# An attention layer pair on eight cores: second feed-forward layer natural, residuals added by VectorE, key and query weights in two loads, new orders

### What does this kernel compute?

```python
# per batch element: x [112, 256], ctx [375, 256]; 16 heads of 16 channels
def _forward(tgt, src, ...):
    x = _layernorm(tgt, ln1_g, ln1_b)
    q, k, v = (_heads(t) for t in jnp.split(x @ sa_wqkv, 3, axis=-1))
    wei = jnp.einsum('bhtd,bhsd->bhts', q, k) * scale
    wei = jnp.where(causal[None, None], wei, NEG_INF)
    wei = jnp.where(tgt_padding_mask[:, None, None, :], NEG_INF, wei)
    wei = jax.nn.softmax(wei, axis=-1)
    result = tgt + _merge(jnp.einsum('bhts,bhsd->bhtd', wei, v)) @ sa_wproj + sa_bproj
    xq = _layernorm(result, ln2_g, ln2_b)
    xs = _layernorm(src, ln2_g, ln2_b)
    k2, v2 = (_heads(t) for t in jnp.split(xs @ ed_wkv, 2, axis=-1))
    q2 = _heads(xq @ ed_wq)
    wei2 = jax.nn.softmax(jnp.einsum('bhtd,bhjd->bhtj', q2, k2) * scale, axis=-1)
    result = result + _merge(jnp.einsum('bhtj,bhjd->bhtd', wei2, v2)) @ ed_wproj + ed_bproj
    h = jax.nn.relu(_layernorm(tgt, ln3_g, ln3_b) @ ff_w1 + ff_b1)      # 256 -> 1024
    return result + (h @ ff_w2 + ff_b2)                                # 1024 -> 256
# then one head of width 256 over the same ctx:
q = x @ Wq.T + bq; k = y @ Wk.T + bk; v = y @ Wv.T + bv
scores = jnp.where(mask == 0, NEG, q @ k.T)
out = softmax(scores) @ v + x
```

### What does the change do?

The second feed-forward layer is computed with rows on partitions: eight products of 256 columns (`ffn_d 0` to `ffn_d 7`) accumulate in one bank, VectorE adds the residual (`pre2`), and two transposes (`pre_T`) bring the sum to the transposed form. The self-attention's residual with its bias, `xb`, is no longer added by an identity product (`sa_xb`) but by VectorE, into `res`; ScalarE's copy of `res` goes. The weights of keys and queries are two tensors with a load each. The loads of yT and wkT move from ScalarE's queue to SyncE's, whose order is new. The three lists of steps are new, banks included. The products that write the mask into the score banks (`sa_hide`) are the same. In `warm 1 4 @2` the first number is the count of products and the second is not used.

```diff
 PE_ORDER = steps("""
-    warm 6 @0, warm 3 @1, cols @2, warm 8 @3, pad @4, x_T 0 @5, x_T 1 @6, k 1 @7, q 1 @0, q 0 @1, k 0 @3,
-    sa_hide 1 @2, sa_hide 3 @5, sa_hide 2 @6, sa_hide 0 @4, sa_s, k1 1 @7, k1 0 @1, v @0, sa_t 3 @3, sa_t 1 @4,
...
-    sa_pv 2 @4, sa_pv 3, sa_pv 1, k2 1 @5, sa_xb @3, sa_R 1 @6, v2 1 @0, sa_half, sa_proj, v2 2 @1, ffn_up 3 @2,
-    ffn_up 7 @6, v2 0 @4, ln2_T 0 @0, ln2_T 1 @7, ffn_up 5 @1, q2 0 @6, ffn_up 4 @0, ffn_up 6 @7, x_s 0 0 @4,
...
-    x_pv 0 2, x_pv 2 1, x_pv 1 0, x_pv 2 2, x_pv 1 1, x_pv 1 2, x_pv 3 0, x_pv 3 1, x_pv 3 2, x_half @1, x_proj,
-    q1 0 @2, q1 1 @5, l1_r2 @3, l1_s @7, v1 2 @0, v1 1 @6, l1_t 0 @1, l1_t 1 @2, l1_out 0 @5, l1_out 1 @0, warm 2 @7
+    warm 1 1 @0, cols @1, warm 1 4 @2, warm 1 7 @3, warm 1 5 @4, pad @5, x_T 0 @6, x_T 1 @7, sa_hide 3 @0, k 0 @2,
+    sa_hide 0 @3, sa_hide 2 @4, k 1 @1, q 0 @5, q 1 @6, sa_hide 1 @7, sa_s, k1 0 @2, k1 1 @5, sa_t 3 @1, v @6,
...
+    ffn_up 2 @6, sa_R 1 @2, sa_pv 0 @5, sa_pv 2 @1, sa_pv 3, sa_pv 1, ffn_up 1 @0, ffn_up 4 @7, sa_half @4, sa_proj,
+    v2 1 @5, v2 0 @6, k2 0 @3, ln2_T 0 @2, ln2_T 1 @0, v2 2 @1, q2 0 @4, q2 1 @2, ffn_up 5 @0, x_s 1 0 @5,
...
+    x_pv 1 2, x_pv 3 0, x_pv 3 1, x_pv 3 2, pre_T 1 @4, x_half @7, x_proj, v1 1 @2, q1 0 @0, q1 1 @1, l1_s @5,
+    l1_r2 @3, warm 1 2 @6, v1 2 @4, v1 0 @7, l1_t 0 @0, l1_t 1 @1, l1_out 0 @6, l1_out 1 @5
...
 DVE_ORDER = steps("""
-    identb, x_stats, padb, cols, x_hat, x_T 1, pad, y_stats, sa_max 0, sa_max 3, sa_max 1, sa_sub 0, sa_sub 1,
+    x_stats, identb, padb, cols, x_hat, pad, x_T 0, y_stats, q 1, sa_max 3, sa_max 1, sa_max 0, sa_sub 0, sa_max 2,
...
             load("x", x_in[:, :], x)
-            load_weight("wqk", wqk, wqk_d)
+            load_weight("wk", wk, wk_d)
             load_weight("y", y_in, y)
+            load_weight("wq", wq, wq_d)
+            load_weight("yT", yT, yT_d)
+            load_weight("wkT", wkT, wkT_d)
             load_weight("wv", wv, wv_d)
+            load_weight("w1", w1, w1_d)
+            load_weight("wproj", wproj, wproj_d)
             load_weight("wkv2", wkv2, wkv2_d)
             load("rows", brow[:, :, :].rearrange("p n c -> p (n c)"), rows.to_broadcast([T, 2 * C]))
-            load_weight("wproj", wproj, wproj_d)
-            load_weight("w1", w1, w1_d)
+            load_weight("w2", w2, w2_d)
...
-            act.dma_start(wkT[:, :, :].rearrange("p c n -> p (c n)"), wkT_d).then_inc(loaded["wkT"], 16)
-            act.dma_start(yT[:, :, :].rearrange("p c n -> p (c n)"), yT_d).then_inc(loaded["yT"], 16)
...
-                if kind == "res":
-                    act.wait_ge(rhat_set, 1)
-                    act.copy(res[:, :], tile("sa_xb")[0:T, 0:C]).then_inc(emptied[BANK["sa_xb"]], 1)
...
+                if kind == "pre2":
+                    t = tile("ffn_d 0")
+                    after(dve, "sa_half")
+                    dve.tensor_tensor(pre2[:, :], t[0:T, 0:C], res[:, :], ALU.add).then_inc(emptied[BANK["ffn_d 0"]], 1)
...
                 if kind == "ln2_stats":
-                    layer_stats("ln2", [tile("sa_xb")[0:T, 0:C]], T, 1)
+                    t = tile("sa_half")[0:T, 0:C]
+                    dve.wait_ge(xb_set, 1)
+                    dve.tensor_tensor(res[:, :], t, xb[:, :], ALU.add).then_inc(emptied[BANK["sa_half"]], 1)
+                    after(dve, "sa_half")
+                    layer_stats("ln2", [res[:, :]], T, 1)
...
-                if kind == "sa_xb":
-                    t = into(s)
-                    pe.wait_ge(xb_set, 1)
-                    mm(t[0:T, 0:C], identf[0:T, 0:T], xb[:, :], start=True, stop=False)
...
-                if kind == "ffn_dn":
-                    t = into(s)
-                    pe.wait_ge(loaded["w2"], 16)
-                    for f in range(FC):
-                        after(pe, f"ffn_up {f}")
-                        mm(t[:, 0:T], w2[:, f, P * n:P * n + P], hT[:, f, :], start=(f == 0), stop=False)
-                    after(pe, "sa_xb")
-                    mm(t[:, 0:T], res[:, P * n:P * n + P], identf[0:T, 0:T], start=False, stop=True)\
-                        .then_inc(filled[BANK[s]], 1)
+                if kind == "ffn_d":
+                    if n == 0:
+                        into(s)
+                    pe.wait_ge(loaded["w2"], 16)
+                    after(pe, f"ffn_up {n}")
+                    last = mm(of_bank("ffn_d 0")[0:T, 0:C], hT[:, n, :], w2[:, n, :], start=(n == 0), stop=(n == FC - 1))
+                    if n == FC - 1:
+                        last.then_inc(filled[BANK["ffn_d 0"]], 1)
+                if kind == "pre_T":
+                    t = into(s)
+                    after(pe, "ffn_d 0")
+                    tr(t[:, 0:T], pre2[:, P * n:P * n + P], identf[0:T, 0:T]).then_inc(filled[BANK[s]], 1)
```

More of the change, by code:

```diff
@@ L46 @@
 PE_ORDER = steps("""
-    warm 6 @0, warm 3 @1, cols @2, warm 8 @3, pad @4, x_T 0 @5, x_T 1 @6, k 1 @7, q 1 @0, q 0 @1, k 0 @3,
-    sa_hide 1 @2, sa_hide 3 @5, sa_hide 2 @6, sa_hide 0 @4, sa_s, k1 1 @7, k1 0 @1, v @0, sa_t 3 @3, sa_t 1 @4,
-    sa_t 0 @5, sa_t 2 @2, y_T 0 @7, y_T 1 @6, ffn_up 0 @3, ffn_up 1 @5, ffn_up 2 @0, k2 0 @7, sa_R 0 @6, sa_pv 0 @2,
-    sa_pv 2 @4, sa_pv 3, sa_pv 1, k2 1 @5, sa_xb @3, sa_R 1 @6, v2 1 @0, sa_half, sa_proj, v2 2 @1, ffn_up 3 @2,
-    ffn_up 7 @6, v2 0 @4, ln2_T 0 @0, ln2_T 1 @7, ffn_up 5 @1, q2 0 @6, ffn_up 4 @0, ffn_up 6 @7, x_s 0 0 @4,
@@ L57 @@
-    q1 0 @2, q1 1 @5, l1_r2 @3, l1_s @7, v1 2 @0, v1 1 @6, l1_t 0 @1, l1_t 1 @2, l1_out 0 @5, l1_out 1 @0, warm 2 @7
+    warm 1 1 @0, cols @1, warm 1 4 @2, warm 1 7 @3, warm 1 5 @4, pad @5, x_T 0 @6, x_T 1 @7, sa_hide 3 @0, k 0 @2,
+    sa_hide 0 @3, sa_hide 2 @4, k 1 @1, q 0 @5, q 1 @6, sa_hide 1 @7, sa_s, k1 0 @2, k1 1 @5, sa_t 3 @1, v @6,
+    y_T 0 @0, y_T 1 @3, sa_t 0 @7, ffn_up 3 @4, sa_t 2 @6, ffn_up 7 @2, ffn_up 0 @3, sa_t 1 @7, k2 1 @4, sa_R 0 @0,
+    ffn_up 2 @6, sa_R 1 @2, sa_pv 0 @5, sa_pv 2 @1, sa_pv 3, sa_pv 1, ffn_up 1 @0, ffn_up 4 @7, sa_half @4, sa_proj,
@@ new lines @@
+    v2 1 @5, v2 0 @6, k2 0 @3, ln2_T 0 @2, ln2_T 1 @0, v2 2 @1, q2 0 @4, q2 1 @2, ffn_up 5 @0, x_s 1 0 @5,
+    x_s 1 1 @6, x_s 2 2 @3, x_s 2 3 @7, x_s 2 0 @4, x_s 0 1 @2, ffn_up 6 @0, ffn_d 0 @1, ffn_d 1, ffn_d 2,
+    x_s 1 2 @0, x_s 0 3 @5, x_s 2 1 @7, ffn_d 3, ffn_d 4, x_s 0 2 @2, x_s 0 0 @4, x_s 1 3 @6, x_s 3 1 @3, ffn_d 5,
+    ffn_d 6, x_s 3 0 @7, x_s 3 2 @5, x_s 3 3 @0, x_t 2 0 @6, ffn_d 7, x_t 1 2 @3, x_t 1 1 @4, x_t 2 2 @2,
+    x_t 0 0 @6, pre_T 0 @1, x_t 2 1 @7, x_t 0 1 @0, x_t 1 0 @3, x_t 3 2 @1, x_t 3 1 @5, x_t 0 2 @4, x_R 0 @6,
@@ L58 @@
+    x_R 1 @3, x_t 3 0 @0, x_pv 0 0 @5, x_pv 2 0 @6, x_pv 0 1, x_pv 2 1, x_pv 0 2, x_pv 1 0, x_pv 1 1, x_pv 2 2,
+    x_pv 1 2, x_pv 3 0, x_pv 3 1, x_pv 3 2, pre_T 1 @4, x_half @7, x_proj, v1 1 @2, q1 0 @0, q1 1 @1, l1_s @5,
+    l1_r2 @3, warm 1 2 @6, v1 2 @4, v1 0 @7, l1_t 0 @0, l1_t 1 @1, l1_out 0 @6, l1_out 1 @5
     """)
 ACT_ORDER = steps("""
-    x_T 0, k 1, q 0, q 1, k 0, sa_exps 3, sa_exp 1, k1 1, sa_exp 0, sa_exp 2, sa_t 3, sa_t 0, v, y_T 0, sa_t 2,
-    sa_R 0, ffn_up 2, sa_R 1, v2 1, v2 2, ln2_T 0, v2 0, ffn_up 5, q2 0, ffn_up 4, ffn_up 6, res, q2 1, x_exp 0 1,
@@ L62 @@
-    x_exp 0 0, x_exp 0 3, x_exp 0 2, x_exp 1 3, x_exp 1 2, ffn_dn 0, x_exp 1 0, x_t 0 1, x_exp 1 1, x_exp 2 2,
-    x_exp 2 3, x_exp 2 0, x_exp 2 1, ffn_dn 1, x_exp 3 3, x_exp 3 1, x_exp 3 0, x_exp 3 2, x_t 1 2, x_t 2 2,
-    x_t 3 2, x_t 1 1, x_t 3 0, x_R 0, l1_exp, v1 0, l1_t 0
+    x_T 1, k 0, q 0, k 1, sa_exps 3, sa_exp 0, sa_exp 1, v, sa_exp 2, y_T 1, sa_t 0, y_T 0, sa_t 2, ffn_up 7, k1 1,
+    sa_t 3, sa_R 0, sa_t 1, k2 1, ffn_up 2, ffn_up 1, ln2_T 1, v2 1, v2 0, ffn_up 4, q2 0, x_exp 1 0, x_exp 2 3,
@@ L65 @@
+    x_exp 0 1, x_exp 2 0, x_exp 1 1, x_exp 2 2, x_exp 2 1, x_exp 0 3, x_exp 1 2, x_exp 1 3, x_exp 3 1, x_exp 0 0,
+    x_exp 0 2, x_exp 3 0, x_exp 3 3, x_t 1 2, x_exp 3 2, x_t 1 1, x_t 1 0, x_t 0 1, x_t 3 1, x_R 0, x_t 2 1,
+    x_t 3 0, x_t 3 2, l1_exp, v1 2, v1 1, l1_t 0
     """)
 DVE_ORDER = steps("""
-    identb, x_stats, padb, cols, x_hat, x_T 1, pad, y_stats, sa_max 0, sa_max 3, sa_max 1, sa_sub 0, sa_sub 1,
-    sa_max 2, sa_sub 2, sa_sum 1, sa_sum 0, y_T 1, sa_rec 0, sa_t 1, ffn_up 1, sa_sum 2, ffn_up 0, k1 0, sa_rec 1,
@@ new lines @@
+    sa_sub 1, sa_sub 2, sa_sum 1, k1 0, ffn_up 3, sa_sum 0, sa_sum 2, sa_rec 0, sa_rec 1, sa_mul 0, ffn_up 0,
+    sa_R 1, sa_mul 1, ln2_stats, ln2_hat, ln2_T 0, k2 0, q2 1, ffn_up 5, v2 2, x_max 1 0, x_max 2 3, x_max 0 1,
+    ffn_up 6, x_max 2 0, x_max 1 1, x_max 2 2, x_max 2 1, x_max 0 3, x_max 1 2, x_max 1 3, x_max 3 1, x_max 0 0,
+    x_max 0 2, x_max 3 0, x_max 3 3, x_t 2 0, pre2, x_max 3 2, pre_T 0, x_rec 0, x_t 0 0, x_rec 1, x_t 0 2, x_t 2 2,
+    x_mul 0, x_R 1, x_mul 1, pre_T 1, r2, q1 0, q1 1, l1_max, v1 0, l1_r2, l1_rec, l1_t 1, l1_out 0, l1_out 1
@@ L116, in build_program @@
     rows = given("rows", [1, 2 * C])
-    wqk_d = given("wqk", [P, CC * 2 * C])
+    wk_d = given("wk", [P, CC * C])
+    wq_d = given("wq", [P, CC * C])
     wv_d = given("wv", [P, CC * C])
```

(48 more changed lines are left out.)

### What does the profiler show before the change?

One profiled execution on the slowest core, in us unless ns is written; L12 is line 12 of the kernel. 1 busy time (PEld: TensorE's weight loads), 2 busy tenths in 40 slices (PEclk: granted clock), 3 DMA queues, 4 the chain that ended last, 5 costly groups with the idle time before them and its releaser, 6 DMA issues.

```text
span 59.7 us, 1403 instructions; the slowest of 8 cores (58.8 to 59.7 us)
## 1 busy us (share of the span) xinstructions
PE 54.5 (91%) x474; PEld 40.1 (67%) x474; DVE 36.2 (61%) x96; ACT 27.5 (46%) x89; POOL 10.7 (18%) x30
## 2 busy tenths in 40 slices
PE   2999978999999999999999999999999996997770
PEld 0333328685679866789795595996988985774630
DVE  1864027629992995195673795977988232457440
ACT  0260026604999330122464999796997400006200
POOL 4913000289950000006700000000000000000000
PEclk9999999999999999999999999999999999999999
DMA  0689989999999987100000000000000000000011
GB/s 0 108 60 294 273 281 322 362 248 333 355 368 342 298 265 250 69 5 0 0 11 5 0 0 0 0 0 0 0 11 0 0 0 0 11 0 0 0 33 44
DMA packets 2562, 6.49 MB, mean 109 GB/s; under 512 B 304, under 2 KB 780, under 8 KB 2300
## 3 DMA queue, kind: packets, MB, share of 16 engines
q1 hardware_dynamic: 2224, 5.74, 32.0%
q10 hardware_dynamic: 332, 0.67, 3.8%
HBM read 6.29 MB, written 0.11 MB: 107 GB/s over the span
## 4 chain that ended last, share of the span: by engine, by line
PE 88%; DVE 3%; ACT 2%; issue 2%; ACTq 0%
PE banks L646 17%; PE banks L664 12%; PE banks L816 8%; PE banks L651 7%; PE banks L797 6%; PE banks L807 6%; PE banks L826 4%; PE banks L683 3%; PE banks L717 3%; PE banks L872 3%; PE banks L852 2%; PE banks L756 2%; PE banks L837 2%; PE banks L706 2%; PE banks L727 2%
## 5 line engine op out<-in xcount | busy, mean ns | idle before, releaser
L412 ACT ACTIVATE prob<-banks,mx_x 112x375 f32<-112x375 f32 x16 | 9.0, 579 | 0.6 <-DVE mx_x L573 0.6
L573 DVE TENSOR_REDUCE mx_x<-banks 112x1 f32<-112x375 f32 x16 | 7.7, 541 | 2.5 <-PE banks L807 2.5
L664 PE MATMUL banks<-warm 128*128 128x512 bf16 x19 | 7.3, 545 | 1.2 <-DVE warm L459 1.2
L816 PEld LDWEIGHTS banks<-identf,prob 112*128 112x128 f32 x48 | 4.8, 141 | 1.3 <-ACT prob L412 0.5
L816 PE MATMUL banks<-identf,prob 112*128 112x112 f32 x48 | 5.6, 263 | 0.0
L664 PEld LDWEIGHTS banks<-warm 128*128 128x128 bf16 x19 | 2.3, 129 | 4.5 <-issue 3.0
L298 POOL TENSOR_TENSOR rstd<-veps,half 112x1 f32<-112x1 f32 (+1 forms) x3 | 2.0, 670 | 17.8 <-DVE veps L453 17.8
L646 PE MATMUL banks<-x3T,w_sb 128*128 128x112 f32 x32 | 4.2, 274 | 0.0
L797 PEld LDWEIGHTS banks<-hT,w_sb 128*128 128x128 f32 x32 | 3.7, 192 | 0.5 <-ACT prob L412 0.5
L553 DVE COPY prob2T<-banks 128x448 f32<-128x448 f32 x6 | 3.6, 619 | 0.7 <-PE banks L816 0.7
L807 PE MATMUL banks<-k2T,qT_x 32*112 32x375 f32 x32 | 4.0, 519 | 0.0
(11 more groups left out here) (138 smaller groups left out, 99.9 us busy)
## 6 DMA issues: line engine op xcount, KB each, us to landing
w_sb<-w SPq DMA_DIRECT2D x2, 1024.0 KB, 14.4
wqk_sb<-wqk SPq DMA_DIRECT2D x1, 512.0 KB, 5.8
wkv_sb<-wkv SPq DMA_DIRECT2D x1, 512.0 KB, 11.6
wproj_sb<-wproj SPq DMA_DIRECT2D x2, 256.0 KB, 13.4
wq_sb<-wq SPq DMA_DIRECT2D x2, 256.0 KB, 14.5
y_in<-y SPq DMA_DIRECT2D x1, 384.0 KB, 8.2
yT_sb<-yT ACTq DMA_DIRECT2D x1, 384.0 KB, 9.9
wkT_sb<-wkT ACTq DMA_DIRECT2D x1, 256.0 KB, 7.8
```

The source lines that it names most:

```text
L412: act.activation(prob2[:, h, 0:J], tile(t)[0:T, 0:J], ACT.Exp, bias=mx["x"][:, h:h + 1], accum_out=sums["x"][:, h:h + 1]).then_inc(emptied ...
L573: dve.tensor_reduce(mx["x"][:, h:h + 1], tile(f"x_s {n} {r}")[0:T, 0:J], AX.X, ALU.max, negate=True)\
L664: mm(banks[:, b, :], warm[:, 0:P], warm[:, :], start=True, stop=True)
L816: last = tr(t[:, T * i:T * i + T], prob2[:, h, P * r:P * r + P], identf[0:T, 0:T])
```

### What were the times without the change?

| | us |
|---|---|
| device time, median of 3 runs (lowest, highest) | 61.55 (61.49, 61.63) |
| device time of the profiled execution | 61.59 |
| span of its slowest core (all cores) | 59.7 (58.8 to 59.7) |
| TensorE busy (share of the span) | 54.5 (91%) |
| VectorE / ScalarE / GpSimd busy | 36.2 / 27.5 / 10.7 |
| warm products, 19 | 7.3 |
| second feed-forward layer in the chain, its two halves | 1.97 and 1.79 |
| last piece of the chain of waits ends | 57.8 |
| TensorE's waits: for warm, x1T, r2T, p1T, l1p | 1.2, 0.6, 0.6, 0.4, 0.3 |
| loads' DMA traffic ends at about | 24 |

### What was expected?

TensorE was taken to bound the kernel, busy 54.5 of 59.7 us. From 61.55 us, 1.5 gained, 0.7 lost at the head and 0.3 for new waits gave 61.05, say 61.0 us, range 59.7 to 62.3.

### Did it help?

Faster: a run takes 3.9% less time than it did.

The changed kernel took 58.95 us (median of 4 runs, 58.75 to 59.44) against 61.52 us for the kernel before (61.09 to 61.63): the ratio is 0.9606, with a 95% interval of 0.953 to 0.968. All medians, ranges and ratios here are over executions in the faster of the two states that a program on all eight cores shows, so one execution of the run with both residuals by TensorE and two of the run with few warm products in the kernel before are not in them.

What follows compares the result with a forecast made beforehand.

Steps and rivals of the forecast that it cites:

- the identity product for `xb`: Ahead of the projection: the identity product that opened it, 0.43 us, goes, with VectorE adding in its place.
- The head: Start of the kernel, up to the first scores: net loss of about 0.7 us, called the doubt.
- 2 us of earlier start: Head: x_T waited behind warm matmuls until 8.14 us though xhat was ready at 6.08, so attention can begin 2 us sooner.
- 2.5 to 3 us of slower work at the low clock: Head: keys, queries, mask products and first scores run largely at 1.2 GHz, 2.5 to 3 us longer on the slowest-rising core.
- should arrive in time: Head: the smaller key load, and y and queries' weights before yT, should arrive in time; no size given.
- The clock itself: Head: warm matmuls of 512 columns at 0.43 to 0.45 us mean 1.2 GHz, although the clock row reads full.
- New waits: From 9.16 to 49.66 us, where the chain shows none: the new orders may open some, 0.3 us allowed.
- The second layer in its natural form: Second feed-forward layer: eight matmuls of 256 columns, 3.5 us, replace 16 taking 3.76, gaining 0.25 us.
- The v1 product in TensorE's wait for `r2T`: One v1 matmul (0.88 us) moves from the busy stretch into the 0.6 us wait for r2T, gaining about 0.6 net.
- VectorE's addition (0.43 us) in the second norm's chain: It lengthens the norm's chain by about 0.45 us, which the fillers v2 and k2 should cover.
- the residual's 0.24 us: Two residual additions by identity (0.22 us each) become two transposes of about 0.1, gaining 0.24 us.

### Why was the forecast wrong?

The direction was right and the size was not: 61.0 us was forecast and 58.95 measured. The main cause of the 2.57 us gained is the middle of the kernel, from the end of the self-attention scores to the first product with v2. TensorE is its bound, and its share fell from 33.05 to 30.98 us. Some 1.6 us of that is products taken out of it: the v1 product moved behind `x_proj` (0.80), the identity product for `xb` (0.43) and the identity products for the residual, which two cheaper transposes replace (0.34). That such products are exposed in full is shown: with both residuals added by TensorE again this stage grew by 0.85 us for two products of 0.43, and the time by 0.4 us. The other gain is 0.6 us at the head, the stage up to the end of the self-attention scores. The miss of 2 us is 1.3 at the head, 0.8 in waits and orders and 0.2 at the moved v1 product, less 0.3 at the second layer and 0.15 at its residual, which comes to about 1.9.

**The head, forecast 0.7 us slower, came out 0.6 us faster. This is the step that failed most.** The forecast set 2 us of earlier start against 2.5 to 3 us of slower work at the low clock, and had the loads and the placing of the mask products only as "should arrive in time", at nothing. On the slowest core the first key product started 2.65 us earlier (6.51 instead of 9.16 us), and from there to the end of the scores it took only 2.05 us more (5.89 instead of 3.84).

The first of these is larger than forecast because the normalized x did not stay where it was, ready at 6.08 us, but was ready at 5.43. Of this, 0.27 us is x itself, whose statistics started at 3.49 instead of 3.76. For the rest, VectorE walks its list in order, and ahead of this step stands the copy of `cols`, a small product that TensorE had made behind nine warm products. With the 17 warm products put back into the changed kernel this copy waited for TensorE on all eight cores, and the normalizing began at 5.02 to 5.59 us (median 5.59), against 4.46 to 5.33 (median 4.61) without. VectorE's statistics ahead of `identb` can hardly have helped: in the kernel before they waited for x itself on seven of the eight cores.

The second is smaller because one of the four mask products now runs in TensorE's wait for the transposed x. Keys and queries lost 1.69 us at the low clock (3.70 against 2.01), as forecast in kind; the mask products of this stretch lost only 0.36 (three in 1.12 against four in 0.76), and the scores nothing.

Three runs bear on it. With the 17 warm products put back the changed kernel took 59.08 us against 58.95, so for the time their count is worth nothing that can be seen; there the stretch from the first key product to the end of the scores took 3.48 us on every core, against 3.84 before with as many of them, so 0.36 us comes with the new order. The kernel before with only the four warm products took 62.33 us, 1.5% slower: on its slowest core the joint load of 512 KB lands at 7.0 us, and the mask products stand in the chain with 1.49 us. And with the two key and query weights awaited together and the mask products behind the query products the changed kernel took 60.24 us. How the gain divides between the loads and the placing of the mask products stays open, as that run changed both.

The clock itself was read rightly. TensorE ran at its 1.2 GHz level until about 7 us before and until about 11 us on the changed kernel's slowest core, where a 448-column product still took 0.37 us at 10.96 us; on core 1 the same product took 0.19 us at 10.54. The Trainium skill, page "TensorE: Matmul & The Clock Gate", section "Part 1: The HAM clock gate (the "warmup" mystery)", gives these two levels, 1.2 GHz by default and 2.4 GHz after activity. This trace agrees: by these figures 448 columns would be 0.373 us at the one and 0.187 us at the other, an estimate, and 0.37 and 0.19 us were measured. All this time the clock row of the profile read 1.00, which the spacing of the products contradicts. The Trainium skill, page "TensorE: Matmul & The Clock Gate", section "Seeing it yourself", says that trace events of the clock gate have been observed to be unreliable.

**New waits, forecast 0.3 us, did not appear; the orders gained instead.** TensorE's gaps in the middle fell from 0.16 to 0.02 us. The two q2 projections stand together with v2 ahead of them and take 0.88 us instead of 0.67 + 0.63, and the transposes of self-attention probabilities 1.55 instead of 1.81. The cross-attention's transposes took 0.1 us less. Against that, scores and other projections took 0.4 us more. That these are effects of the order alone is read from the traces; no run changed it by itself.

**The second layer in its natural form, forecast to gain 0.25 us, lost 0.07** (3.76 to 3.83 us). Eight products at 0.44 would be 3.5. They stand in four pieces between score products and transposes, and two pieces of two products took 1.05 us each instead of 0.88.

**The v1 product in TensorE's wait for `r2T`, forecast to gain 0.6 us net, is worth 0.8.** The mechanism was right. The term missed that q1's eight passes directly behind other products take 0.88 us, and 1.12 behind the wait. With v1 put among the `x_pv` products the kernel took 60.13 us, 1.1 to 1.2 us slower, of which 0.3 is the price of that particular place.

Right as forecast were the 0.43 us of the identity product for `xb`, and that VectorE's addition (0.43 us) in the second norm's chain is covered by v2 and k2. Of the residual's 0.24 us the middle shows more, 0.34 (0.44 to 0.10), as the second transpose stands in the tail and has a piece of 0.25 us there, so 0.09 in all. By the forecast's own terms (0.88 us of product in a wait of 0.6) the tail would be 0.3 us longer; it was 0.17.

### What carries over to other kernels?

Where one engine bounds a stage, count its products: two of 0.43 us put back made the stage 0.85 us longer, while VectorE's addition of 0.43 us, with other products to cover it, left no gap. Warm-up products are not a fixed good or evil. Ask whether real work could run in their place, whether its inputs have landed, and what else queues behind them; at half clock but 2.65 us earlier the slowest core came out the same here, and with the old loads and orders it was worse. Filling a wait can be worth more than its length, as the products behind it then start without a gap, but a tile moved elsewhere inherits the wait for its bank, 0.6 us of idle time in one run here. And read more cores than the slowest before naming a cause: in one run the slowest waited 0.5 us longer for a load that held most others up by 0.1 us or not at all.

### What did the runs show of the hardware that was not expected?

- A f32 pass of 128x112 took 0.126 us at the high clock (16 in 2.01) and 0.234 us at the low one (16 in 3.75, in the kernel before with four warm products). The 32 passes of the row-tiled scores took 0.98 to 1.06 us on most cores of all runs and 1.18 to 1.59 on four cores of three runs; on the slowest of these the four mask products just ahead had taken 0.37 us each, the low level.
- The end of the head scatters by 1.35 us over the cores of one execution of the changed kernel (11.05 to 12.40) and by 1.45 us before (11.55 to 13.00), while the middle agrees on six of eight cores to 0.03 us (30.76 to 30.79). What the device time shows of a change is therefore blurred by the head alone, and a stage's length is the sharper measure.
- A group of f32 products behind products of another form (tiled scores) or behind a wait took 0.17 to 0.24 us more than the same group behind its like: 1.05 against 0.88 for two of 256 columns, 1.12 against 0.88 for four of 112 columns.
- x (112 KB, the first load of its queue) may arrive later when the key and query weights (512 KB together) came right behind it. VectorE's statistics of x started at 3.52 us on the mean of eight cores with these two loads ahead of y, and at 3.15 to 3.28 us in the five profiles with y between them. This is one profile of each kernel, so it is not shown as an effect of the order.
- The same cast of 128x128 on VectorE (`identb`) took 1.65 us at 1.67 us of the kernel before and 0.22 us at 4.24 us of the changed one. Why was not tried.
